# Roped attention with two sine/cosine tables, gathers one a turn, and output products and other tasks in other turns

## The diff under test

There are now two tables, used by alternate batches. Angles are made in place in the table that will hold their sines, so the tile `ang_tmp` is gone. RA and RS wait for other things. In the roped task list, Y0 goes from turn 0 to 4, Y1 from 4 to 5 and KX3 from 5 to 7 (Y0, Y1 and KX3 are those of the group before); RS stays in turn 4. Several QN, QR and KR tasks move one turn. The gathers and their additions go to other turns, at most one a turn after turn 0, the last ones in the second group. In this loop, two of the four gather targets are now in the second table.

```diff
-        "Y0< KR6< PR0 GP4 GP5 GP6 GP7", "MX1 KR7<", "NB1 KX2< W0< PX0", "Q0 RA0 GA12< GA13<", "Y1< RS0 GA14< GA15<", "KX3<",
-        "Q1", "W2<", "KV0 QN0 GA4 GA5", "KV1 QN1 GA6 GA7", "KV2 QR0", "KV3 QR1 RA1 RA2", "OX0 KN0 QR2", "KV4 QR3", "KV5 KR0",
-        "KV6 W1 KR1 RA3 GP8", "MX0 GP9", "NB0 QX0 GP10", "KV7 RA4 GP11", "KX0 KN1", "KV8 KR2", "KV9 KR3", "KV10 RA5 RA6 GA8",
-        "OX1 N0 GA9", "KV11 GA10", "KX1 KN2 GA11", "KV12 KR4 RA7 GP12", "KV13 KR5 NZ0 GP13", "KV14 RA8 GP14",
-        "QX1 KN3 NX0 GP15",
+        "KR6< PR0 GP4 GP5 GP6 GP7", "MX1 KR7<", "NB1 KX2< W0< PX0", "Q0 RA0", "Y0< RS0", "Y1<", "Q1", "KX3< W2< QN0",
+        "KV0 QN1 GA8<", "KV1 QR0 GA9<", "KV2 QR1 GA10<", "KV3 QR2 RA1 RA2 GA11<", "OX0 KN0 QR3", "KV4 KR0", "KV5 KR1 GP12<",
+        "KV6 W1 RA3 GP13<", "MX0 GP14<", "NB0 QX0 GP15<", "KV7 RA4", "KX0 KN1", "KV8 KR2", "KV9 KR3", "KV10 RA5 RA6 GA4 GA12<",
+        "OX1 N0 GA5 GA13<", "KV11 GA6 GA14<", "KX1 KN2 GA7 GA15<", "KV12 KR4 RA7 GP8", "KV13 KR5 NZ0 GP9", "KV14 RA8 GP10",
+        "QX1 KN3 NX0 GP11",
...
-            cs = st.sb("cs", [P, 2, KT, half])
+            cs = [st.sb(f"cs{i}", [P, 2, KT, half]) for i in range(2)]
...
-            ang_tmp = st.sb("ang_tmp", [P, 2, KT, half])
-            ang, tmp = ang_tmp[:, 0, :, :], ang_tmp[:, 1, :, :]
...
+            def tables_of(g):
+                return cs[((g + 1) // KVH if attend else 0) % 2]
+            def angles_of(g):
+                tables = cs[(g // KVH + 1 if attend else 0) % 2]
+                return tables[:, 1, :, :], tables[:, 0, :, :]
...
+                if attend:
+                    return flat2(cs[1][:, j % 2, 0:4, :])
                 return flat2(o_rows[:, 2 * (j % 2):2 * (j % 2) + 2, :])
...
                     def RS(g, _i):
-                        if attend:
-                            act.wait_ge(k_ready, rotated_k[("KR", g - 1, 2 * len(KB) - 1)])
-                        for i, (angle, table) in enumerate(((ang, cs[:, 1, :, :]), (tmp, cs[:, 0, :, :]))):
-                            act.wait_ge(angles, 2 * (turn_of_batch(g) - 1) + i + 1)
-                            act.activation(table, angle, ACT.Sin).then_inc(tab_ok, 1)
+                        act.wait_ge(angles, 2 * turn_of_batch(g))
+                        for angle in angles_of(g):
+                            act.activation(angle, angle, ACT.Sin).then_inc(tab_ok, 1)
...
+                        ang, tmp = angles_of(g)
                         if i == 0:
...
-                            if turn_of_batch(g) > 1:
-                                dve.wait_ge(tab_ok, 2 * (turn_of_batch(g) - 1))
+                            if attend and g > KVH:
+                                dve.wait_ge(k_ready, rotated_k[("KR", g // KVH * KVH - 2, 2 * len(KB) - 1)])
```

More of the change, by code:

```diff
@@ L1413, in KR @@
                         pool.wait_ge(item_free, number[("KV", g, t1 - 1)] + 1)
-                        products(rows, n, cs[:, 0, t0:t1, :].unsqueeze(2).to_broadcast([P, n, 2, half]),
-                                 cs[:, 1, t0:t1, :].unsqueeze(2).to_broadcast([P, n, 2, half]))
+                        products(rows, n, tables_of(g)[:, 0, t0:t1, :].unsqueeze(2).to_broadcast([P, n, 2, half]),
+                                 tables_of(g)[:, 1, t0:t1, :].unsqueeze(2).to_broadcast([P, n, 2, half]))
                     def QR(g, i):
@@ L1425, in QR @@
                         pool.wait_ge(q_scaled, normed_q[("QN", g, q)])
-                        products(rows, REP, cs[:, 0, CTILES + q, :].unsqueeze(1).unsqueeze(1).to_broadcast([P, REP, 2, half]),
-                                 cs[:, 1, CTILES + q, :].unsqueeze(1).unsqueeze(1).to_broadcast([P, REP, 2, half]))
+                        products(rows, REP, tables_of(g)[:, 0, CTILES + q, :].unsqueeze(1).unsqueeze(1).to_broadcast([P, REP, 2, half]),
+                                 tables_of(g)[:, 1, CTILES + q, :].unsqueeze(1).unsqueeze(1).to_broadcast([P, REP, 2, half]))
                     def shift(n):
@@ L1537, in KR @@
                         dve.wait_ge(item_free, number[("KV", g, t1 - 1)] + 1)
-                        dve.tensor_tensor(bs, rows, cs[:, 1, t0:t1, :].unsqueeze(2).to_broadcast([P, n, 2, half]), ALU.mult)
-                        step(dve.tensor_tensor(bc, rows, cs[:, 0, t0:t1, :].unsqueeze(2).to_broadcast([P, n, 2, half]),
+                        dve.tensor_tensor(bs, rows, tables_of(g)[:, 1, t0:t1, :].unsqueeze(2).to_broadcast([P, n, 2, half]), ALU.mult)
+                        step(dve.tensor_tensor(bc, rows, tables_of(g)[:, 0, t0:t1, :].unsqueeze(2).to_broadcast([P, n, 2, half]),
                                                ALU.mult))
```

## What the kernel has to compute

```python
def _rope(x, pos):
    inv_freq = 1.0 / THETA ** (jnp.arange(0, HD, 2, dtype=jnp.float32) / HD)
    freqs = pos.astype(jnp.float32)[:, None, :, None] * inv_freq
    emb = jnp.concatenate((freqs, freqs), axis=-1)
    return x * jnp.cos(emb) + _rotate_half(x) * jnp.sin(emb)
...
q = _rope(q, draft_position_ids)
k = _rope(k, full_position_ids)
...
scores = jnp.einsum('bhqd,bhkd->bhqk', q, k) * SCALE
probs = jax.nn.softmax(scores, axis=-1)
attn = jnp.einsum('bhqk,bhkd->bhqd', probs, v)
...
return attn @ Wo.T
```

## Where the time went without the edit

| what | value |
|---|---|
| median of 3 executions | 3547.29 us |
| profiled execution, its own time | 3551.81 us |
| its span | 3550.1 us |
| PE busy | 3300.8 us, 93% |
| DVE busy | 2283.9 us, 64% |
| ACT busy | 2250.7 us, 63% |
| POOL busy | 1545.9 us, 44% |

### Its profile

How to read it: one execution, slowest core, us unless ns; L and a number is a source line. 1 busy time by engine, 2 the same in 40 slices (tenths; PEclk the granted TensorE clock), 3 DMA queues, 4 the chain that set the end, 5 groups by cost and what they waited for, 6 DMA issues and landing times. The chain is left out here.

```text
span 3550.1 us, 64164 instructions
## 1 busy us (share of the span) xinstructions
PE 3300.8 (93%) x23332; PEld 2862.7 (81%) x23332; DVE 2283.9 (64%) x4549; ACT 2250.7 (63%) x5204; POOL 1545.9 (44%) x1568
## 2 busy tenths in 40 slices
PE   6858968999999999998899999897999999999999
PEld 5658967999989989997666665586999989999888
DVE  8976756776676676666777777435555555555544
ACT  3326746777777777774566676416777777777743
POOL 0012137767676667663121120203555555555534
PEclk8879979999999999999899999899999999999999
DMA  5206522211120120102101100213211121110011
GB/s 192 93 24 230 210 107 70 86 62 37 43 79 31 37 91 31 37 25 80 44 1 38 38 1 1 77 39 131 76 67 60 43 74 43 69 59 31 30 40 39
DMA packets 74457, 227.83 MB, mean 64 GB/s; under 512 B 7780, under 2 KB 29472, under 8 KB 69152
## 3 DMA queue, kind: packets, MB, share of 16 engines
q1 hardware_dynamic: 67538, 184.04, 14.6%
q0 software_dynamic: 3696, 37.68, 2.8%
q10 hardware_dynamic: 2910, 2.01, 0.2%
HBM read 178.60 MB, written 45.11 MB: 63 GB/s over the span
## 5 line engine op out<-in xcount | busy, mean ns | idle before, releaser
L1188 PE MATMUL ps<-a_v_rows,a_ring 128*128 128x129 f32 (+1 forms) x7168 | 937.2, 276 | 8.0 <-DVE a_o_rows L1598 6.4
L1572 DVE SCALAR_TENSOR_TENSOR a_peak<-ps,a_k_rstd,a_peak 128x512 f32<-128x512 f32 (+1 forms) x768 | 575.9, 750 | 569.5 <-ACT a_ring L1309 559.8
L1309 ACT ACTIVATE a_ring<-ps,a_k_rstd 128x512 f32<-128x512 f32 (+1 forms) x896 | 616.6, 689 | 476.2 <-PE ps L1178 433.3
L1188 PEld LDWEIGHTS ps<-a_v_rows,a_ring 128*128 128x128 f32 (+1 forms) x7168 | 877.5, 192 | 23.6 <-ACT a_ring L1324 7.1
L1436 POOL TENSOR_TENSOR a_ring<-a_ring,a_negb 128x512 f32<-128x512 f32 (+1 forms) x506 | 642.4, 1292 | 236.3 <-ACT a_negb L1318 228.4
L1324 ACT ACTIVATE a_ring<-a_ring 128x512 f32<-128x512 f32 (+1 forms) x896 | 563.6, 632 | 14.5 <-DVE a_ring L1589 9.4
L1176 PE MATMUL ps<-a_qt,a_kt 128*128 128x512 f32 (+1 forms) x896 | 424.6, 474 | 18.6 <-DVE a_peak L1572 14.3
L1076 PEld LDWEIGHTS ps<-a_wr,a_ct 128*128 128x128 f32 (+1 forms) x2496 | 353.0, 189 | 48.1 <-issue 13.6
L1076 PE MATMUL ps<-a_wr,a_ct 128*128 128x256 f32 (+1 forms) x2496 | 373.6, 287 | 13.5 <-DMA a_ct<-ctx_lo 13.3
L1178 PE MATMUL ps<-a_qt,a_kt 128*128 128x512 f32 (+1 forms) x896 | 355.4, 397 | 0.0
L1177 PE MATMUL ps<-a_qt,a_kt 128*128 128x512 f32 (+1 forms) x896 | 354.2, 395 | 0.0
(11 more groups left out here) (469 smaller groups left out, 6012.9 us busy)
## 6 DMA issues: line engine op xcount, KB each, us to landing
a_wr<-a_w SPq DMA_DIRECT2D x96, 512.0 KB, 4.3
a_w<-a_wr SPq DMA_DIRECT2D x32, 512.0 KB, 3.9
a_wr<-a_w SPq DMA_DIRECT2D x48, 256.0 KB, 3.7
a_ct<-ctx_hi SPq DMA_DIRECT2D x8, 1090.0 KB, 5.8
a_ct<-ctx_lo SPq DMA_DIRECT2D x8, 1090.0 KB, 8.8
f_we<-in_f_experts SPq DMA_DIRECT2D x8, 1088.0 KB, 9.1
ctx_hi<-a_ct SPq DMA_DIRECT2D x4, 1602.0 KB, 5.4
ctx_lo<-a_ct SPq DMA_DIRECT2D x4, 1602.0 KB, 9.4
```

The lines of the kernel that those rows point to most:

```text
L1188: ins = pe.matmul(m.ps[:, 6 + i // 2, (i % 2) * 256:(i % 2) * 256 + VW], slot(n)[0:r, i * P:(i + 1) * P], v_rows[u // NG % 2][0:r, t, :], ...
L1309: act.activation(slot(n)[0:r, :], m.ps[0:r, SCORE_BANKS[n % 2], :], ACT.Copy, scale=k_rstd[0:r, g % 2, t:t + 1]).then_inc(kept, 1)
L1572: dve.scalar_tensor_tensor(out=peak[0:r, :], in0=m.ps[0:r, SCORE_BANKS[n % 2], :], scalar=k_rstd[0:r, u // NG % 2, t:t + 1], in1=(slot(n - ...
```

## Expected

TensorE was taken to bound the loop of turns. Gains of 4.5 us at the sine turns and 2.4 in the first group, less 0.9 for turn 0, made 6.0 us, giving 3541 us, range 3535 to 3548.

## Measured

Change in run time: -0.41%.

| what | before | after |
|---|---|---|
| median | 3550.43 us (6 executions, 3545.53 to 3555.18) | 3535.29 us (6 executions, 3532.39 to 3537.69) |
| ratio, with its 95% interval | 1 | 0.9959 (0.9949 to 0.9969) |
| profiled execution, span | 3550.1 us | 3534.4 us |

A forecast was written before the change was run, and what follows sets the result against it.

The forecast's parts named there:

- the class that was held the less likely: Whole kernel: faster by over 0.2%, given a chance of 0.42, against 0.46 for within 0.2%.
- TensorE bounds the loop, and only its stalls can be won back: Loop of turns: TensorE is busy for all of 70 us, so moving tasks wins back only its few idle places.
- Sine turns: Sine turn of each of three batches: Y1 fills one TensorE wait, a second shortens; 1.5 us a batch, 4.5 in all.
- First group: First group: ScalarE's exponential no longer waits for a GpSimd subtraction behind gathers, so about 2.4 us comes back.
- The gathers meet slack in the second group: Second group: the gathers moved there meet an engine with slack; no loss was counted.
- Two tables take no time off: Sines: two tables and sines in place save nothing, as no such wait shows and instructions stay as many and as long.
- The short turn 0: Turn 0 of 15 groups: without Y0, VectorE may be late for the maximum's transposes; 0.9 us taken off the gain.
- the gathers' term: First group: about 2.4 us back because the gathers leave the turns where ScalarE's first exponential waits.
- the deduction: Turn 0 of 15 groups: 0.9 us taken off the gain because the turn becomes short for TensorE.

## Afterwards

### Why the prediction was right in its direction and too small in its size

The layer runs as 16 groups (a batch and a key/value head each) of 30 turns, some 69 us a group. Sine turns are those in which ScalarE takes the sines for the next batch, one in each of groups 3, 7 and 11, counted from 0.

The main cause is the order of tasks, which fills or removes stalls of TensorE in few places: its idle time in the loop of turns fell from 18.8 to 8.8 us, and the loop became 14.0 us shorter. Most of it comes from two sets of moves. With the output products Y0, Y1 and the key block KX3 alone put back, the kernel took 3543.8 us, 8.5 more than the 3535.3 of the change. With the gathers and their additions alone put back it took 3540.1 us, 4.8 more; with QN, QR and the first KR tasks put back 3537.0, 1.7 more. The three sum to 15.0 of the 15.1 us measured, closer than the noise allows: each median stands on executions that spread over 5 us or more. With the whole old list but two tables and sines in place it took 3549.0 us, a ratio of 0.9997 (0.9988 to 1.0007) to before.

The forecast was a gain of 6.0 us, and 15.1 were measured, with an interval of 11 to 18. The time fell into the range of 3535 to 3548 us by 0.3 us, and that is luck: the forecast started from a median of 3547.3 us for the kernel before, which more executions put at 3550.4. From 3547.3 the measured gain would have led to 3532.2 us, outside the range. The gain of 0.41% also lies in the class that was held the less likely, faster by over 0.2%.

Point by point:

- **TensorE bounds the loop, and only its stalls can be won back.** Right. Groups that hold none of the special turns took 69.0 us before and after, with TensorE busy all of 70 us in both.
- **Sine turns: 1.5 us a batch, 4.5 in all.** Right in mechanism and nearly exact for the stall: 71.5 us became 70.03, or 1.46 us, in each undisturbed sine group. Y1 took the place of 0.45 us of transposes under the sines, and 2.02 us of idle became 0.59. The three groups together won 6.0 us and not 4.5, as the clock stood at its lower level for 3.4 us behind one of the three stalls before, which made that group 1.65 us longer; the forecast had no term for it.
- **First group: 2.4 us.** The wait itself shrank from 3.62 to 1.31 us, by 2.3, as forecast. But the term was mis-sized: the first group became 5.25 us shorter, and with the gathers and additions put back it was 5.5 longer again. Two things were left out. The stall of 3.62 us was followed by a stretch at a granted clock of 0.52. Behind the 1.31 us of the kernel after the clock stayed up; it has a slow stretch of its own earlier in the group, and the net difference is some 1.5 us. And the additions GA4 to GA7 (gathered rows added to x, two a turn in VectorE) had held up the scores: without them turns 10 to 14 won 1.7 us. Some of the 5.25 us is chance: in four kernels with the gathers and additions in the old turns the first group took 59.2 to 60.9 us, in four with them moved 55.0 to 55.6, or 4.6 us between the means.
- **The gathers meet slack in the second group.** Wrong. GpSimd's share of busy time (two thirds) hid that its subtractions stand together in three or four turns. Gathers between them made ScalarE wait 3.50 us; with the last four gathers moved behind them the second group fell from 68.72 to 66.23 us. The change won 2.2 us in its early turns and gave 2.4 back. With the gathers and additions alone put back 1.8 of the 2.2 were lost again, as four additions returned to its turns 3 and 4.
- **Two tables take no time off.** Right: with two tables and sines in place but the old order of tasks, the kernel took 3549.0 us against 3549.8 before.
- **The short turn 0: 0.9 us off.** Wrong, it costs nothing. The ordinary groups are 69.0 us in both kernels, and in the kernel after TensorE is 1.4 us ahead at turn 1 and has given it back by turn 8, when Y0 and Y1 are done.
- **Left out altogether.** The moves of QN, QR and KR had no term: a VectorE pass that makes angles took 2.45 us beside GpSimd's work and takes 1.35 since these moves, and each of two groups won 0.7 us. The last group won 1.2 us from the moved output products. It has no next group to prepare, so its turn 6 waited 0.90 us for the outputs, and Y1 now fills that. With Y0, Y1 and KX3 alone put back, that group was 1.17 us longer again.

So the step that failed is the sum of 6.0 us: by the two profiles the gathers' term should have been about 5 and not 2.4, the deduction zero and not 0.9, and terms of 1.2 (the last group), 1.5 (the angle passes) and 1.65 us (the half clock behind one sine turn) were missing.

What stays open: the medians exceed the turns for the output products (8.5 us against 7.3 when put back, and 10.7 against 6.2 when moved alone). The noise can cover both, as the 10.7 us has an interval of 6 to 14. Stretches at half clock that come in some executions only are a candidate: one of the three equal sine stalls of the kernel before had one, 1.65 us long in the turns, and none of the three with the old list and two tables had. No run isolates them.

### What to carry to other kernels

Where one engine bounds a pipeline, list the few turns in which it idles and ask what work of its own, free of the late engine, could stand right there. The length of each round, start to start, shows gains and give-backs that the shares of busy time hide. A helper engine with a third of its time free can still be full in the turns that matter: look at those turns before putting anything more into them. A stall can also cost what the bounding engine's clock loses after it.

### What the runs showed of the hardware

- **The clock after a stall.** TensorE's granted clock fell to its lower level after a single idle time of 1.90 us (mean 0.62 over the next 4.5 us) or 3.6 us (0.52 over 7 us). It did not always: in the first group of the eight kernels it fell behind waits of 1.76 to 1.97 us in six and stayed at 1.00 behind waits of 1.72 and 1.82 us in two. After 1.09 and 0.93 us close together it fell in one of three equal places of the kernel before, and in none of the six such places with the old list and two tables or with the output products put back. The kernel before, behind the place where it fell:

```profile
758.00:761.00 3.00, 3.00 (x16) 3.00 (x16) 3.00 (x5) 1.95 (x3) 2.83 (x4) 0.50 0.02 5
```

- **The clock and chance.** Ahead of the loop the tasks were the same in all kernels, but the first turn's third scores matmul started at 538.5 us in the profile before and between 531.8 and 536.4 in the other seven. One of the seven differs from the kernel before only in the turns of Y0, Y1 and KX3, inside the loop, and it started at 533.4. In the stretch from 480 to 535 us the granted clock was 0.63 before and 0.69 to 0.75 in the others. The 2.5 us by which the profiles before and after differ ahead of the loop are within this spread.
- **VectorE beside GpSimd.** A pass of VectorE with two inputs in SBUF, 1.15 us alone, took 2.46 us when it started beside a subtraction of GpSimd's with two sums behind it. The second of these sums, 0.73 to 0.75 us alone, took 1.64. The Trainium skill, "SBUF — State Buffer", section "Who interferes with whom", says that a VectorE instruction with two SBUF inputs contends with a GpSimd instruction that reads SBUF, that the port pair they share is an exclusive lock, and that the order of issue decides who blocks. This case's trace agrees in kind, with the 2.46 us for 1.15 and the 1.64 for 0.73.
- **What a gather costs its issuer.** Each indirect gather of the loop held GpSimd for 0.95 to 1.09 us, with 0.16 to 0.31 us of idle ahead of it:

```profile
573.65 0.95 POOL L1444 DMA_INDIRECT a_o_rows<-y_slots,slot  x1 [0.30 <-issue]
574.62 1.27 POOL L1436 TENSOR_TENSOR a_ring<-a_ring,a_negb 128x512 f32<-128x512 f32 x1
```

(from the kernel before, first group). The subtraction starts 0.02 us behind the end of the gather, so it is this time that stood in front of it.
